# Folding the context keys' weights into the query weights, and routing on raw rows, in a four-stage decoder layer

## The diff under test

- The product of the query and the key weights is made once, in round 0 (`fold_weights`), and stored over the query weights. The scores of the cross attention then multiply with the raw context rows, and the product of context and key weights, 4 matmuls of 128x128 on 128x512 a round, goes.
- What the biases add to a score row is made by `row_constants`, 8 matmuls of one column a round, in the fourth slot ahead of the context scores. It takes one more turn in the ring of PSUM banks.
- The router's weights are centred once, the router transposes raw rows, both tiles' logits lie in one bank, and `rstd` comes in as the scale of the exponential. The normalised rows, which only the experts read, are made after the row maxima.
- The group norm's scaling of `oT` is done half by VectorE and half by ScalarE.
- The four softmax weights of the cross attention are scaled in two pairs, and in full rounds the first product of the context's values stands ahead of the router's transposes.

Declarations, constants, the numbers of waits and one input's layout are left out below.

```diff
@@ -95,13 +95,15 @@
     turns = [["rT0", "rT1"] * s4, [], ["keyT"] * s4, [], [], [], [], ["pT0", "pT1"] * s3, [], ["qT3"] * s1]
-    sums = [["gvar", "kx0", "kx1", "vx0"] * s3, ["route0", "route1"] * s4 + ["wo0", "wo1"] * s3, ["qa0", "qb0"] * s1,
-            ["kv0"] * s1 + ["qx0", "qx1"] * s3, ["qa1"] * s1 + ["x0", "x1"] * s3, ["qb1"] * s1 + ["x2", "x3"] * s3,
+    sums = [["gvar", "vx0"] * s3, ["route"] * s4 + ["wo0", "wo1"] * s3, ["qa0", "qb0"] * s1,
+            ["kv0"] * s1 + ["qx0", "qx1"] * s3, ["qa1"] * s1 + ["rq", "x0", "x1"] * s3, ["qb1"] * s1 + ["x2", "x3"] * s3,
             ["kv1"] * s1, ["vx1"] * s3, ["h0"] * s3, ["gmean"] * s2 + ["h1"] * s3]
+    if stages == (1, 2):
+        sums[0] = ["cpw", "cmw", "small", "fold"]
     if stages == (1,):
...
     if last:
-        sums[0], sums[1] = ["gvar", "kx0", "kx1"], ["wo0", "wo1", "vx0", "route0", "route1"]
+        sums[0], sums[1] = ["gvar"], ["wo0", "wo1", "vx0", "route"]
     for s in range(UNITS + 2):
...
@@ -330,6 +335,9 @@
                     sp.wait_ge(normed[1], 2 * TT * b)
+                    alone(sp)
+                    bank, turn = turns["rT1"]
+                    sp.wait_ge(full[bank], turn)
                     alone(sp)
...
@@ -502,28 +510,41 @@
-            def context_key(n):
-                ps, freed = filled(act, sums, f"kx{n}")
-                nc.scalar.activation(kx[:, n, :], ps, ACT.Identity, bias=col[:, KB + n:KB + n + 1]).then_inc(freed, 1)
+            def fold():
+
+                ps, freed = filled(act, sums, "fold")
+                nc.scalar.copy(wx_sb[:, 0, :, :], ps.rearrange("p (a b) -> p a b", a=TT)).then_inc(freed, 1)
...
+                if rd.first(3) and n == 0:
+                    act.wait_ge(folded, 3)
                 ps, freed = filled(act, sums, f"qx{n}")
-                nc.scalar.activation(qx[:, n, :], ps, ACT.Identity, bias=neg_qb[:, n:n + 1], scale=-1.0).then_inc(freed, 1)
+                nc.scalar.activation(qx[:, n, :], ps, ACT.Identity, bias=neg_w[:, n:n + 1], scale=-1.0).then_inc(freed, 1)
...
                 bank, _ = sums[f"x{q}"]
-                nc.scalar.activation(pr[:, q, :], psum[:, bank, :], ACT.Exp, bias=lowx[:, q:q + 1], scale=-1.0,
+                nc.scalar.activation(pr[:, q, :], psum[:, bank, :], ACT.Exp, bias=biasx[:, q:q + 1], scale=-1.0,
                                      accum_out=denx[:, q:q + 1]).then_inc(free[bank], 1)
-            def route(t):
-                act.wait_ge(rmax_in, (r - 2) * TT + (t + 1))
-                bank, _ = sums[f"route{t}"]
-                nc.scalar.activation(pexp[:, t, :], psum[:, bank, 0:EXPERTS], ACT.Exp, bias=rnm[:, t:t + 1],
-                                     scale=1.0, accum_out=rden1[:, t:t + 1]).then_inc(free[bank], 1)
+            def route():
+                act.wait_ge(rmax_in, r - 1)
+                bank, _ = sums["route"]
+                for t in range(TT):
+                    k = 2 * TT + t
+                    ins = nc.scalar.activation(pexp[:, t, :], psum[:, bank, t * EXPERTS:(t + 1) * EXPERTS], ACT.Exp,
+                                               bias=rnm[:, t:t + 1], scale=rstd[:, k:k + 1], accum_out=rden1[:, t:t + 1])
+                ins.then_inc(free[bank], 1)
+
+            def group_scale():
+
+                act.wait_ge(step[3], (r - 1) * STEPS[3] + 3)
+                for j in range(UNITS // 2, UNITS):
+                    ins = nc.scalar.activation(oT[:, j, :], oT[:, j, :], ACT.Identity, bias=gb[:, j:j + 1], scale=ga[:, j:j + 1])
+                ins.then_inc(gdone[1], 1)
...
@@ -556,26 +573,31 @@
+            last = s3 and not s1 and not s2
             if "a" in part:
...
                         nc.scalar.copy(part_sum[:, n % 2, :], ps).then_inc(freed, 1)
-                unit(0, gap0)
-                if s3:
-                    context_key(1)
+                unit(0)
+                if rd.key == 0:
+                    ps, freed = filled(act, sums, "cpw")
+                    nc.scalar.copy(part_sum[:, 0, 0:EXPERTS], ps[:, 0:EXPERTS]).then_inc(freed, 1)
+                    fold()
                 if s4:
-                    halves(turns, "rT0", rT[:, 0:2, :])
-                    halves(turns, "rT1", rT[:, 2:4, :])
+                    for t in range(TT):
+                        halves(turns, f"rT{t}", rT[:, :, t * P:(t + 1) * P])
+                if s3 and last:
+                    group_scale()
                 if s3:
                     halves(sums, "vx0", vx[:, 0:2, :])
+                if s3 and not last:
+                    group_scale()
                 if s4:
-                    route(0)
-                    route(1)
+                    route()
                 unit(1)
...
                 return
-            last = s3 and not s1 and not s2
             unit(2, None if last else gap2)
...
@@ -796,10 +817,16 @@
             def lowest_context(*queries):
+                if s3 and 0 in queries:
+                    ps, freed = filled(dve, sums, "rq")
+                    after(3, vec.tensor_scalar(rowx[:, :], ps[:, 0:4], both[:, 0:1], None, ALU.add))
+                    dve.sem_inc(freed, 1)
                 if s3:
...
                         ps, _ = filled(dve, sums, f"x{q}")
-                        vec.tensor_reduce(lowx[:, q:q + 1], ps, AX.X, ALU.min).then_inc(xmax, 1)
+                        after(3, vec.tensor_reduce(lowx[:, q:q + 1], ps, AX.X, ALU.min))
+                        vec.tensor_scalar(biasx[:, q:q + 1], lowx[:, q:q + 1], rowx[:, q:q + 1], rowx[:, q:q + 1],
+                                          ALU.subtract, ALU.add).then_inc(xmax, 1)
...
@@ -826,6 +853,20 @@
+            def normal_result():
+
+                if not isinstance(r, int) or r > 2:
+                    dve.wait_ge(row_done, (r - 2) * 16)
+                for t in range(TT):
+                    normalise(1, TT + t, x1[:, t, :], row[:, t, 0:D], r - 2)
+
+            def normal_weights(n):
+
+                emptied(dve, sums, f"x{2 * n + 1}")
+                after(3, vec.reciprocal(rdenx[:, 2 * n:2 * n + 2], denx[:, 2 * n:2 * n + 2]))
+                for q in (2 * n, 2 * n + 1):
+                    vec.tensor_scalar(pr[:, q, :], pr[:, q, :], rdenx[:, q:q + 1], None, ALU.mult).then_inc(xnorm, 1)
+
             def first_half():
...
@@ -833,11 +874,8 @@
                     vec.tensor_scalar(gve[:, :], ps[:, 0:UNITS], EPS, None, ALU.add).then_inc(freed, 1)
-                if s4:
-                    if not isinstance(r, int) or r > 2:
-                        dve.wait_ge(row_done, (r - 2) * 16)
-                    for t in range(TT):
-                        normalise(1, TT + t, x1[:, t, :], row[:, t, 0:D], r - 2)
+                if s4 and last:
+                    normal_result()
                 if s2:
...
@@ -845,14 +883,25 @@
                     reciprocals(0)
+                if rd.key == 0:
+                    ps, freed = filled(dve, sums, "cmw")
+                    mean = ps[:, 0:EXPERTS].unsqueeze(1).broadcast_to([P, KC, EXPERTS])
+                    vec.tensor_tensor(wr_sb[:, :, :], wr_sb[:, :, :], mean, ALU.subtract).then_inc(freed, 1)
+                    ps, freed = filled(dve, sums, "small")
+                    vec.tensor_copy(u[:, :], ps[:, 0:TT]).then_inc(folded, 1)
+                    vec.tensor_copy(both[:, :], ps[:, 2 * TT:2 * TT + 1]).then_inc(folded, 1)
+                    vec.tensor_scalar(neg_w[:, :], ps[:, TT:2 * TT], -1.0, None, ALU.mult).then_inc(folded, 1)
+                    dve.wait_ge(folded, 3)
+                    alone(dve)
+                    dve.sem_inc(freed, 1)
                 if s3:
...
                     after(3, vec.tensor_tensor(gb[:, :], gnb[:, :], gsq[:, :], ALU.subtract))
-                    for j in range(UNITS):
+                    for j in range(UNITS // 2):
                         ins = vec.tensor_scalar(oT[:, j, :], oT[:, j, :], ga[:, j:j + 1], gb[:, j:j + 1], ALU.mult, ALU.add)
-                    ins.then_inc(gdone, 1)
+                    ins.then_inc(gdone[0], 1)
                 if s2:
...
@@ -861,10 +910,14 @@
                 if s4:
-                    for t in range(TT):
-                        ps, _ = filled(dve, sums, f"route{t}")
-                        after(4, vec.tensor_reduce(rmx[:, t:t + 1], ps[:, 0:EXPERTS], AX.X, ALU.max))
-                        vec.tensor_scalar(rnm[:, t:t + 1], rmx[:, t:t + 1], -1.0, None, ALU.mult).then_inc(rmax_in, 1)
+                    ps, _ = filled(dve, sums, "route")
+                    after(4, vec.tensor_reduce(rmx[:, :], ps[:, 0:TT * EXPERTS].rearrange("p (t e) -> p t e", t=TT), AX.X, ALU.max))
+                    dve.wait_ge(rooted[1], (r - 1) * (2 * TT))
+                    alone(dve)
+                    vec.scalar_tensor_tensor(out=rnm[:, :], in0=rmx[:, :], scalar=-1.0, in1=rstd[:, 2 * TT:3 * TT],
+                                             op0=ALU.mult, op1=ALU.mult).then_inc(rmax_in, 1)
+                    if not last:
+                        normal_result()
```

(102 more changed lines are left out.)

## The computation

```python
x = x + diff_attention(layernorm(x), ...)          # 16 heads, causal, two softmaxes per head, group norm over each head
# cross attention, n = batch; here the width of x is the sequence (512) and its 256 tokens are the channels
q = einsum('ndl,ed->nle', layernorm(x), QW) + Qb
k = einsum('ndl,ed->nle', ctx, KW) + Kb
v = einsum('ndl,ed->nle', ctx, VW) + Vb
x = x + swapaxes(softmax(q @ k^T) @ v)
# router: 64 experts, the best 8 of each token, at most 64 tokens per expert
probs = softmax(layernorm(x) @ router_w.T);  wts, idx = top_k(probs, 8)
x = x + moe(layernorm(x), wts, idx)                # experts of width 192
```

## The kernel as it stood

| | before |
|---|---|
| median of 3 runs | 1826.75 us (1825.51 to 1827.24) |
| the profiled execution's own time | 1829.51 us |
| its span | 1826.7 us |
| TensorE busy, whole span | 1697.4 us (93%) |
| TensorE busy, 1000 to 1100 us | 98.47 of 100 us |
| VectorE, ScalarE, GpSimd busy, 1000 to 1100 us | 80.33, 52.59, 42.43 us |
| TensorE busy, 1450 to 1500 us | 38.34 of 50 us |
| granted TensorE clock, 1000 to 1100 us | 1.00 of full speed |

### Profiler output for the unedited kernel

How to read it: one execution, slowest core, us unless ns; L and a number is a source line. 1 busy time by engine, 2 the same in 40 slices (tenths; PEclk the granted TensorE clock), 3 DMA queues, 4 the chain that set the end, 5 groups by cost and what they waited for, 6 DMA issues and landing times. The chain is left out here.

```text
span 1826.7 us, 30796 instructions
## 1 busy us (share of the span) xinstructions
PE 1697.4 (93%) x9312; PEld 871.8 (48%) x9312; DVE 1318.6 (72%) x3685; ACT 824.4 (45%) x2949; POOL 703.5 (39%) x905
## 2 busy tenths in 40 slices
PE   6789999999999999999999999999999878489996
PEld 2354545454555555555555555555555444233332
DVE  3476778778787878787878788787878774565553
ACT  0454545454545454545454546364645451123221
POOL 2344444444444444343434343444444330124432
PEclk9789999999999999999999999999999989689998
DMA  5000101010101001010101010101010405299996
GB/s 206 22 24 12 47 26 47 24 46 24 46 24 36 35 34 36 34 36 24 47 23 47 23 47 23 47 23 47 23 36 12 192 12 230 99 352 371 376 369 186
DMA packets 47524, 153.87 MB, mean 84 GB/s; under 512 B 3888, under 2 KB 4144, under 8 KB 47216
## 3 DMA queue, kind: packets, MB, share of 16 engines
q1 hardware_dynamic: 40304, 135.41, 19.6%
q0 software_dynamic: 7168, 17.83, 4.2%
HBM read 126.47 MB, written 26.76 MB: 84 GB/s over the span
## 5 line engine op out<-in xcount | busy, mean ns | idle before, releaser
L427 POOL TENSOR_SCALAR ex<-ex,rden 128x128 f32<-128x128 f32 (+1 forms) x512 | 403.9, 805 | 510.1 <-DVE cmul L710 510.1
L485 ACT ACTIVATE ex<-psum,low 128x128 f32<-128x128 f32 (+1 forms) x1024 | 416.5, 421 | 390.6 <-DVE low L701 390.5
L961 PE MATMUL psum<-wqkv_sb,xT 128*128 128x512 f32 x768 | 351.2, 601 | 1.8 <-DVE wqkv_sb L826 1.8
L701 DVE TENSOR_REDUCE low<-psum 128x2 f32<-128x256 f32 (+1 forms) x512 | 259.5, 549 | 54.5 <-PE psum L994 54.5
L961 PE MATMUL psum<-wo_sb,oT 128*128 128x512 f32 x512 | 227.8, 599 | 9.0 <-ACT pexp L525 5.1
L719 DVE SCALAR_TENSOR_TENSOR diff<-ex,cmul 128x128 f32<-128x128 f32 (+1 forms) x512 | 191.2, 435 | 40.1 <-POOL ex L427 40.0
L961 PEld LDWEIGHTS psum<-wqkv_sb,xT 128*128 128x128 f32 x768 | 138.8, 190 | 153.5 <-issue 153.5
L485 ACT ACTIVATION_READ_ACCUMULATOR ex<-psum,low 128x1 f32 x1024 | 210.6, 206 | 0.0
L406 POOL TENSOR_SCALAR ve<-mv 128x1 f32<-128x1 f32 x96 | 21.9, 228 | 375.8 <-DVE mv L660 375.5
L493 ACT COPY diffT<-psum 128x384 f32<-128x384 f32 x256 | 111.2, 494 | 101.3 <-PE psum L971 100.4
L961 PEld LDWEIGHTS psum<-wo_sb,oT 128*128 128x128 f32 x512 | 95.5, 191 | 120.4 <-issue 115.3
(11 more groups left out here) (173 smaller groups left out, 2380.1 us busy)
## 6 DMA issues: line engine op xcount, KB each, us to landing
w_slot<-wexp SPq DMA_DIRECT2D x32, 1536.0 KB, 17.2
w_slot<-wexp SPq DMA_DIRECT2D x32, 768.0 KB, 18.7
table<-row SPq DMA_DIRECT2D x16, 576.0 KB, 2.9
xt<-x SPq DMA_DIRECT2D x16, 512.0 KB, 3.4
xT<-xturn SPq DMA_DIRECT2D x16, 512.0 KB, 3.4
ct<-ctx SPq DMA_DIRECT2D x16, 512.0 KB, 3.3
x<-x SPq DMA_DIRECT2D x16, 512.0 KB, 3.5
out<-x SPq DMA_DIRECT2D x16, 512.0 KB, 2.8
```

Source lines behind the costliest of these rows:

```text
L427: ins = nc.gpsimd.tensor_scalar(ex[:, j % 2, 2 * h, s], ex[:, j % 2, 2 * h, s], rden[:, j % 2, k:k + 1], None, ALU.mult)
L485: ins = nc.scalar.activation(ex[:, j % 2, q, s], psum[:, q, s], ACT.Exp, bias=low[:, j % 2, k:k + 1], scale=-1.0, accum_out=den[:, j % 2, ...
L701: ins = vec.tensor_reduce(low[:, j % 2, at:at + 2], psum[:, 2 * h:2 * h + 2, t * P:P + 2 * t * P], AX.X, ALU.min)
L961: return nc.tensor.matmul(out_, lhsT, rhs, start=start, stop=stop)
```

## On the chip

The kernel now needs 3.3% more time.

The changed kernel takes 1887.49 us (median of 4 runs, 1884.58 to 1888.59) against 1826.38 us before (median of 4 runs): 1.0332 times as long, 95% interval 1.032 to 1.0344, or 61 us more.

The account below looks back on a forecast made before the run. TensorE's work, plus any wait the change opened, was taken to bound the loop. Terms of +3 us (15 rounds), +4.5 (round 0) and -3 (last two rounds), summed as +4, gave 1831 us, range 1812 to 1842.

Parts of the forecast that it names:

- work removed and added: Full round, TensorE: context keys' product of 3.68 us removed, row constants of 1.8 us added, net 1.8 us less.
- the wait and where the gain goes: Between the first two sets of scores: TensorE waits nearly 2 us, so the second come 1.4 us earlier, not 3.7.
- its terms of +3, +4.5 and -3 us: 15 full rounds add 3 us, folding in round 0 about 4.5, the last two rounds give back 3; summed as +4.
- a round costs what TensorE works, plus whatever wait the change opens.: Loop of full rounds: TensorE is busy 98.47 of 100 us, so its work plus any opened wait sets the round.
- the balance of a round without the clock: Full round: 1.4 to 1.8 us gained against 1.8 us of row constants, so level to 0.4 us longer.
- Mis-sized: round 0: Round 0: folding the weights, with two hand-overs to other engines, adds about 4.5 us.
- Right in direction: the end: Last two rounds: the halved scaling and the earlier transposes give back 3 us.
- The way to the other side: Between the scores no wait opens; 1.8 us off 15 rounds, about 1800 us, half 1815; faster by over 0.2%: 0.32.

## Review

### Why the prediction was wrong

**Main cause.** Folding the weights took a product of 3.4 us a round off TensorE, but it had stood where TensorE would otherwise wait for ScalarE's exponentials. A wait of 2.06 us opened there in each full round, and behind 12 of 13 such waits (160 to 1400 us) the granted clock fell to half (1.2 GHz of 2.4), nine times for 6.8 us and three times for 10.2. With 1.9 us of spare matmuls put into the gap, and nothing else changed, the clock stayed at full, a round (from one variance product of the group norm to the next) fell from 96.26 to 93.18 us on average and the kernel from 1887.49 to 1842.3 us. So 45 of the 61 us hang on that wait. They are the clock's and not the wait's own: the one round of the changed kernel with the wait and without the fall took 93.4 us, as the same round does with the gap filled, and those with a fall 96.0 to 97.8. The remaining 16 us are round 0 and a slightly longer round, less what the end gives back (below), so even with the gap filled the change doesn't pay (1842.3 us against 1827.04 before, measured together).

The Trainium skill, in "TensorE: Matmul & The Clock Gate", section "HAM oscillation — how this bites in real kernels", tells of a matmul kernel whose clock fell back at each step because it waited between short bursts, and prices the loss at half of the time spent at the low clock. The traces agree in kind, with a pause that is a small part of the round. Priced that way, as an estimate, the falls of these 13 rounds, 92 us at half clock in all, cost 3.5 us a round; with the gap filled the rounds were 3.1 us shorter.

**Right: work removed and added.** The prediction put the row constants at 1.8 us, at the pace of their weight loads, and the net work at 1.8 us less a round. In the changed kernel the constants start at 1055.43 us and the next product at 1057.13: 1.70 us. The removed product was 3.44 us (8 instructions 0.43 us apart), so the net is 1.7 us less. In "TensorE: Matmul & The Clock Gate", section "LDWEIGHTS (loading the stationary operand)", the Trainium skill gives a weight load of P columns P / 1.2 ns, which makes 107 ns for 128. The trace agrees: these 16 loads came 106 ns apart.

**Right: the wait and where the gain goes.** It said that nearly 2 us of waiting would open between the first two sets of scores, and that the second would come 1.4 us earlier and not 3.7. They came 1.30 us earlier, behind a wait of 2.06 us. Two small slips changed nothing: the waits of the loop before, put at about 1 us a round, sum to 1.4 us when the two smaller rows of that view are counted too (17.7 us in 13 rounds), and its terms of +3, +4.5 and -3 us make +4.5, not +4.

**The step that failed: "a round costs what TensorE works, plus whatever wait the change opens."** The wait was priced at its own length, and the work behind it at full speed. The runs show that work at half clock, for 3.1 us more a round. In the kernel before, no wait in the loop was over 0.9 us and the clock read 1.00 throughout, so the loop held no case of it. Its last rounds did: a wait of 1.90 us between two sets of scores, and half clock right behind it, although TensorE was then busy for 6.68 of 6.80 us. Three waits of 1.65 us stand close ahead of it, so this shows the two side by side, not that the one wait alone did it.

```profile
1488.42 0.60 PE L989 MATMUL psum<-tri_b,ident_b 64*64 64x256 bf16 x4 [1.90 <-ACT ex L485]
```

```profile
1488.30:1495.10 6.80, 6.68 (x31) 4.49 (x32) 4.60 (x13) 3.52 (x12) 3.18 (x4) 0.50 0.00 0
```

The rival "the wait opens and the clock goes with it" was not named. At 3.1 us a round for 15 rounds it would have given 1831 + 46, about 1877 us.

**Nearly right: the balance of a round without the clock.** It said level to 0.4 us longer. With the gap filled, a round is 0.46 us longer than before: the output product starts 1.48 us earlier (8.55 us behind the variance product, before 10.03), the row constants cost 1.70, and two waits for VectorE are 0.2 us longer together. Splitting the scaling between two engines cost little: with the gap filled TensorE waits 0.2 us a round for ScalarE's half.

**Mis-sized: round 0.** Folding there was predicted to cost 4.5 us; measured were 11.9 up to the group norm's first variance product. The fold ran at half clock, after a wait for ScalarE that already stood there, and moved the second scores by 8.8 us; the clock fell again behind later waits of that round. This term varies with the clock's pattern: with 2 of the 8 row-constant matmuls a round (1872.12 us), which leaves the code of round 0 as it is, that product came 7.1 us earlier. The mean clock up to it was 0.90 there and 0.82 in the changed kernel. No run took the fold out by itself.

**Right in direction: the end.** For the halved scaling and the earlier transposes of the last rounds 3 us less were predicted; from the last variance product on it was 5 less. No run separates the two.

**The way to the other side** that the prediction named, a wait that does not open and 1.8 us gained a round, did not come about.

What stays open is which wait brings a fall, and for how long; it doesn't go by the wait's length alone. Waits of 2.06 us between the scores brought 6.8 or 10.2 us of half clock, and none behind one of 13. With the second product of the context's values moved from the eighth slot into the gap (1852.46 us), a wait of 2.16 us opened in the eighth slot, and 7 of 13 brought 3.4 us. With the keys' product of the kernel before made for one batch alone (1833.81 us), a wait of 2.74 us stood ahead of the router's transposes; 9 of 13 came with a fall, all but one of 3.4 us. Nor were the other parts of the change, such as the routing on raw rows, measured one by one.

### What to carry to other kernels

Before taking work off the bounding engine, ask what that work covers: where a chain through other engines ends behind it, the gain stops at the chain's end, and the rest becomes a wait. On TensorE price such a wait twice, for its length and for the work behind it at half clock, once it is clearly longer than the waits that the kernel already bears at full clock. If it can't be closed by moving work in that isn't needed elsewhere, spare matmuls in the gap can be worth more than they cost; a part of the gap may nearly do (with 1.2 us of wait left the clock fell behind one of 13 waits, and the median was 1843.44 us against 1842.3 with the gap full). Look at the clock round by round: a mean of 1.00 over 13 rounds hid a fall of 6.8 us.

### What the hardware showed that was not expected

- Behind 2.06 us without a matmul, in a loop in which TensorE was otherwise busy 98% of the time, the clock fell to half, in the round shown 1.4 us after work had resumed, and stayed there for 6.8 us of unbroken work, in three rounds for 10.2. In one round of 13 it did not fall.
- Waits of 1.2 us in each round left the clock at full behind 12 of 13. Waits of 2.16 and 2.74 us elsewhere brought shorter falls than those of 2.06 us, and not behind each of them.
- With 3.4 us less TensorE work in each of 15 rounds, and nothing added (the context keys' product made once and not in each round), the kernel before became 7 us slower (1833.81 us), and its rounds without a fall took the 92.7 us that they took before; with 1.9 us of work added in each of 15 rounds, the changed kernel became 45 us faster.
